# First step of each lane of a GRU from gathered embedding rows, the other steps from a projected table

## What was changed

The first step of each lane no longer reads the projected table. Sixteen gathers take the embedding rows of position 0 straight from the input table, as soon as the indices are computed. TensorE turns them, ScalarE and VectorE split them in a high and a low part as they do with the table's chunks, and three matmuls for each gate multiply them by the input weights. As the state is zero then, the recurrent product of the first step is left out. The four first steps stand behind the projection of the last chunk and ahead of all others; the schedule of the other 49 positions follows, with 98 full steps of lanes 0 and 1, 49 full steps of lane 2 between half steps of lane 3, and 49 half steps alone. The step buffers move to the part of `table_rows` that chunks 21 and 22 used. 784 gathers from the projected table are left. The diff without its declarations:

```diff
@@ -51,24 +51,30 @@
     parts: int
 
 
-def schedule(T):
+def schedule(steps):
 
 
     lanes = [(lane, 0, LANE) for lane in range(LANES)]
     a, b = (3, 0, HALF), (3, HALF, HALF)
-    order = [lanes[0], lanes[1]] * T + [lanes[2], a, lanes[2], b] * (T // 2) + [a, b] * (T - T // 2)
+    order = [lanes[0], lanes[1]] * steps
+    for i in range(steps):
+        order += [lanes[2], (a, b)[i % 2]]
+    order += [b, a] * (steps - 1 - steps // 2) + [b]
 
     def units(g):
-        if g < 2 * T:
+        if g < 2 * steps:
             return 0, 0, False
         return (1, 1, False) if order[g][2] == LANE else (2, 0, True)
 
-    return order, 2 * T, units, [range(0, 4), range(4, 6), range(6, 8)]
+    return order, 2 * steps, units, [range(0, 4), range(4, 6), range(6, 8)]
 
 
 def plan(T, chunks):
 
-    order, split_from, units, groups = schedule(T)
+
+    order, split_from, units, groups = schedule(T - 1)
+    order = [(lane, 0, LANE) for lane in range(LANES)] + order
+    split_from += LANES
     RING = 8
     taken = [0] * (2 * LANES)
     latest = [-1] * (2 * LANES)
@@ -78,9 +84,9 @@
         halves = range(2 * lane + c0 // HALF, 2 * lane + (c0 + width) // HALF)
         t = taken[halves[0]]
         assert all(taken[h] == t for h in halves)
-        slots = [(place + i) % RING for i in range(len(halves))]
-        place += len(halves)
-        freed = max(user[s] for s in slots)
+        slots = [(place + i) % RING for i in range(len(halves))] if t else []
+        place += len(slots)
+        freed = max((user[s] for s in slots), default=-1)
         for s in slots:
             filled[s] += 1
             user[s] = g
@@ -105,12 +111,12 @@
             parts += 1
             b.parts = parts
     for i in range(len(chunks)):
-        blocks[4 * i].vocab = i
+        blocks[LANES + 4 * i].vocab = i
 
 
     unit = 0
     for g, b in enumerate(blocks):
-        front, behind, b.early = units(g)
+        front, behind, b.early = units(g - LANES) if b.t else (0, 0, False)
         b.front, b.behind = range(unit, unit + front), range(unit + front, unit + front + behind)
         unit += front + behind
     assert unit % 2 == 0
@@ -121,7 +127,7 @@
                 parts = blocks[latest[h]].parts if i == 0 else 0
                 for b in blocks:
                     if 2 * len(pairs) in (*b.front, *b.behind):
-                        assert blocks.index(b) > max(latest[h], 4 * len(chunks) - 4)
+                        assert blocks.index(b) > max(latest[h], LANES + 4 * len(chunks) - 4)
                 pairs.append(Pair(2 * h, v0, width, parts))
     assert len(pairs) == 2 * LANES * len(chunks)
     return blocks, pairs, unit // 2
...
@@ -194,10 +201,11 @@
         copy_f = sb("copy_f", [P, 1])
 
 
-        steps_sb = table_rows[:].rearrange("p k n g -> p (k n g)")[:, 0:3 * SETS * LANE].rearrange("p (a b c) -> p a b c", a=3, b=SETS)
+        steps_sb = table_rows[:].rearrange("p k n g -> p (k n g)")[:, TPC * G:TPC * G + 3 * SETS * LANE].rearrange("p (a b c) -> p a b c", a=3, b=SETS)
         r_sb, cand, kept = steps_sb[:, 0], steps_sb[:, 1], steps_sb[:, 2]
         rowsT_hi = state_hi[:, 2:4]
         rowsT_lo = state_lo[:, 2:4]
+        first_rows = logits[:].rearrange("p n v -> p (n v)")[:, 0:NT * H].rearrange("p (n h) -> p n h", n=NT)
         freeze_row = state[0:1, 2, 0:G]
         scratch = logits[:].rearrange("p n v -> p (n v)")
         ids_sb = scratch[:, 0:NT * T].bitcast(I32)
...
@@ -365,22 +373,25 @@
             nc.gpsimd.affine_select(out=ident[:], in_=ident[:].bitcast(F32), compare_op=ALU.not_equal, fill=1.0, base=0,
                                     pattern=[[-1, P]], channel_multiplier=1).then_inc(s_ident, 1)
             if VP > V:
-                nc.gpsimd.memset(embT_hi[:, V:VP].bitcast(F32), 0.0)
-                nc.gpsimd.memset(embT_lo[:, V:VP].bitcast(F32), 0.0)
-            for lane in range(2):
-                nc.gpsimd.memset(state[:, lane], 0.0).then_inc(s_start, 1)
+                nc.gpsimd.memset(embT_hi[:, V:VP].bitcast(F32), 0.0).then_inc(s_zeroed, 1)
+                nc.gpsimd.memset(embT_lo[:, V:VP].bitcast(F32), 0.0).then_inc(s_zeroed, 1)
+
+            pool.wait_ge(s_math, MATH_STEPS)
+            for n in range(NT):
+                nc.gpsimd.indirect_dma_start(
+                    first_rows[:, n], None, emb,
+                    bass.IndirectOffsetOnAxis(ap=first_index[:, n:n + 1], axis=0)).then_inc(s_first, 16)
 
             for k in range(STORES):
                 pool.wait_ge(s_table[k], 16 * stores_of(k, len(CHUNKS)))
             pool.wait_ge(s_freeze_out, 16)
             pool.wait_ge(s_copies, 16)
 
-            pool.wait_ge(s_math, MATH_STEPS)
-            for b in blocks:
+            for b in blocks[LANES:]:
                 for i, slot, n, tile in tiles_of(b):
                     if b.freed >= 0:
                         if i == 0:
-                            pool.wait_ge(s_turned, b.freed + 1)
+                            pool.wait_ge(s_turned, b.freed + 1 - LANES)
                         elif i == 1:
                             pool.wait_ge(s_rec, 2 * b.freed + 3)
                         elif i == 2:
@@ -423,12 +434,26 @@
             transpose_rows(0)
             transpose_rows(1)
             pe.wait_ge(s_w_in_parts, 2)
+            def transpose_first(lane):
+
+                i = len(CHUNKS) + lane
+                if lane == 0:
+                    pe.wait_ge(s_first, 16 * NT)
+                pe.wait_ge(s_rowsT_lo, i - 1)
+                for n in range(TPL):
+                    turned = nc.tensor.transpose(x_ps[:, i % 2, n * P:(n + 1) * P], first_rows[:, lane * TPL + n],
+                                                 ident[:].bitcast(F32))
+                turned.then_inc(s_rowsT_ps, 1)
+
             for i in range(len(CHUNKS)):
                 project(i)
                 if i + 2 < len(CHUNKS):
                     transpose_rows(i + 2)
-
-
+                else:
+                    transpose_first(i + 2 - len(CHUNKS))
+
+            if VP > V:
+                pe.wait_ge(s_zeroed, 3)
             pe.wait_ge(s_small, 16 * 3)
             pe.wait_ge(s_w_rec_parts, 2)
             pe.wait_ge(s_proj_dve, tiles_made(len(CHUNKS))[1])
@@ -456,6 +481,20 @@
             def add_low(bank, low, gate):
                 return nc.tensor.matmul(bank, w_rec_hi[:, gate * H:(gate + 1) * H], low, start=False, stop=True,
                                         skip_group_check=True)
+
+            def first_step(g, b):
+
+                pe.wait_ge(s_rowsT_lo, len(CHUNKS) + g + 1)
+                if g >= SETS:
+                    pe.wait_ge(s_state, g - SETS + 1)
+                high, low = (s[:, b.lane, :] for s in (state_hi, state_lo))
+                for gate, bank, s_done in ((1, r_ps, s_rec), (2, c_ps, s_rec), (0, z_ps, s_z_in)):
+                    cols = slice(gate * H, (gate + 1) * H)
+                    nc.tensor.matmul(bank[:, g % SETS], w_in_hi[:, cols], high, start=True, stop=False)
+                    nc.tensor.matmul(bank[:, g % SETS], w_in_lo[:, cols], high, start=False, stop=False)
+                    nc.tensor.matmul(bank[:, g % SETS], w_in_hi[:, cols], low, start=False, stop=True).then_inc(s_done, 1)
+                if g + 2 < LANES:
+                    transpose_first(g + 2)
 
             def vocabulary(i):
 
@@ -496,10 +535,7 @@
                     pe.wait_ge(s_gather[slot], 16 * 2 * use)
                 pe.wait_ge(s_z, g + 1)
                 add_rows(r_bank, b, 1, True)
-                if b.t == 0:
-                    pe.wait_ge(s_start, 2 if b.lane < 2 else 4)
-                if g >= SETS:
-                    pe.wait_ge(s_state, max(b.prev, g - SETS) + 1)
+                pe.wait_ge(s_state, max(b.prev, g - SETS) + 1)
                 if not b.split:
                     add_state(r_bank, h, 1, False).then_inc(s_rec, 1)
                     add_state(c_bank, h, 2, True).then_inc(s_rec, 1)
@@ -525,7 +561,10 @@
                     unit_beside(w)
 
             for g, b in enumerate(blocks):
-                step(g, b)
+                if b.t == 0:
+                    first_step(g, b)
+                else:
+                    step(g, b)
 
             for u in range(BESIDE, len(pairs)):
                 i, pair = u - BESIDE, pairs[u]
@@ -557,10 +596,20 @@
                             act.wait_ge(s_copies, 16)
                     nc.scalar.copy(table_rows[0:m, i % STORES, j, :], (z_ps, r_ps)[j // 2][0:m, 1, 0:G]).then_inc(s_proj_act, 1)
 
+            def first_high(lane):
+
+                i = len(CHUNKS) + lane
+                act.wait_ge(s_rowsT_ps, i + 1)
+                if lane == 2:
+                    act.wait_ge(s_proj, tiles_made(len(CHUNKS))[0])
+                nc.scalar.copy(state_hi[:, lane], x_ps[:, i % 2]).then_inc(s_rowsT_hi, 1)
+
             table_high(0)
             for i in range(len(CHUNKS)):
                 if i + 1 < len(CHUNKS):
                     table_high(i + 1)
+                else:
```

(57 more changed lines are left out.)

## The computation

```python
V, H, B, T = 12500, 128, 2048, 50          # 2048 sequences of 50 ids; table of V rows
x = emb_table[input_ids]                   # [B, T, H]
xp = x @ kernel + b_i                      # [B, T, 3H]
def step(h, xt):                           # h starts at zero
    rec = h @ rec_kernel + b_r
    z = sigmoid(xz + rz)                   # xz, xr, xh: thirds of xt; rz, rr, rh: thirds of rec
    r = sigmoid(xr + rr)
    hh = tanh(xh + r * rh)
    return z * h + (1 - z) * hh
last = the state at the last position that the mask counts
logits = last @ emb_table.T                # [B, V]
```

## Where the time went without the edit

| | |
|---|---|
| time, median of 3 runs | 1210.09 us (1208.69 to 1210.14) |
| profiled execution, its own time | 1211.6 us |
| its span in the profile | 1209.8 us |
| PE (TensorE) busy | 1069.8 us, 88% |
| DVE (VectorE) busy | 798.7 us, 66% |
| ACT (ScalarE) busy | 693.9 us, 57% |
| POOL (GpSimd) busy | 764.0 us, 63% |
| gathers, L390 | 800, of 953 ns each |
| mean rate to and from device memory | 242 GB/s |

### Its profile

One profiled execution on the slowest core, in us unless ns is written; L12 is line 12 of the kernel. 1 busy time (PEld: TensorE's weight loads), 2 busy tenths in 40 slices (PEclk: granted clock), 3 DMA queues, 4 the chain that ended last, 5 costly groups with the idle time before them and its releaser, 6 DMA issues.

```text
span 1209.8 us, 17546 instructions
## 1 busy us (share of the span) xinstructions
PE 1069.8 (88%) x6031; PEld 806.8 (67%) x6031; DVE 798.7 (66%) x1481; ACT 693.9 (57%) x1203; POOL 764.0 (63%) x812
## 2 busy tenths in 40 slices
PE   7968877777777778778899999999999999999997
PEld 6954444444444444444587888888888888888765
DVE  5645565555555556555777788888888877777544
ACT  4444344444444444444567777777777788888543
POOL 0017777777777777777777777777777777663000
PEclk9989999999999999999999999999999999999999
DMA  8986665666565666566688899989999999997798
GB/s 262 350 315 175 168 175 165 175 167 175 167 175 166 176 166 177 167 174 166 172 273 292 271 294 294 294 295 296 295 295 295 296 306 323 306 307 258 246 344 318
DMA packets 127495, 294.29 MB, mean 243 GB/s; under 512 B 18096, under 2 KB 33456, under 8 KB 127408
## 3 DMA queue, kind: packets, MB, share of 16 engines
q0 software_dynamic: 51200, 157.34, 46.1%
q1 hardware_dynamic: 76208, 135.84, 31.3%
HBM read 171.30 MB, written 121.81 MB: 242 GB/s over the span
## 4 chain that ended last, share of the span: by engine, by line
PE 51%; POOL 29%; issue 11%; DMA 7%; DVE 2%; ACT 0%; SPq 0%; DVEq 0%; ACTq 0%
POOL gathered L390 29%; PE x_ps L473 6%; PE x_ps L474 6%; PE x_ps L475 6%; DMA out_dram<-logits 4%; PE r_ps L440 3%; PE z_ps L453 3%; PE r_ps L453 3%; PE c_ps L440 2%; PE z_ps L440 2%; PE c_ps L457 2%; PE r_ps L454 2%; PE c_ps L453 2%; PE z_ps L454 2%; PE c_ps L454 2%
## 5 line engine op out<-in xcount | busy, mean ns | idle before, releaser
L390 POOL DMA_INDIRECT gathered<-gate_table,index x800 | 762.1, 953 | 339.6 <-issue 209.1
L590 ACT ACTIVATE table_rows<-r_ps,zr_bias 128x512 f32<-128x512 f32 (+1 forms) x250 | 151.1, 605 | 199.7 <-PE r_ps L448 162.2
L723 DVE SCALAR_TENSOR_TENSOR c_ps<-c_ps,bias_sb,table_rows 128x512 f32<-128x512 f32 (+1 forms) x250 | 162.8, 651 | 132.5 <-PE c_ps L448 99.5
L592 ACT ACTIVATE z_ps<-z_ps,zr_bias 128x512 f32<-128x512 f32 (+1 forms) x250 | 144.2, 577 | 184.6 <-PE z_ps L448 143.6
L582 ACT ACTIVATE logits<-x_ps,nan_row 128x512 f32<-128x512 f32 (+1 forms) x325 | 214.4, 678 | 45.4 <-PE x_ps L475 27.8
L728 DVE TENSOR_TENSOR table_rows<-z_ps,state 128x512 f32<-128x512 f32 (+1 forms) x250 | 145.0, 580 | 113.8 <-ACT z_ps L592 113.6
L440 PE MATMUL r_ps<-ident,gathered 128*128 128x128 f32 x800 | 107.7, 248 | 118.3 <-issue 106.3
L732 DVE SCALAR_TENSOR_TENSOR c_ps<-z_ps,table_rows 128x512 f32<-128x512 f32 (+1 forms) x250 | 147.7, 591 | 60.5 <-ACT table_rows L599 60.3
L440 PEld LDWEIGHTS r_ps<-ident,gathered 128*128 128x128 f32 x800 | 84.8, 141 | 137.0 <-issue 129.4
L735 DVE TENSOR_TENSOR state<-table_rows,c_ps 128x512 f32<-128x512 f32 (+1 forms) x250 | 145.2, 581 | 26.1
L599 ACT ACTIVATE table_rows<-c_ps,bias_sb 128x512 f32<-128x512 f32 (+1 forms) x250 | 149.7, 599 | 16.7 <-PE c_ps L440 15.3
(11 more groups left out here) (97 smaller groups left out, 1542.5 us busy)
## 6 DMA issues: line engine op xcount, KB each, us to landing
out_dram<-logits SPq DMA_DIRECT2D x192, 512.0 KB, 4.7
gate_table<-table_rows SPq DMA_DIRECT2D x24, 768.0 KB, 5.2
gathered<-gate_table,index POOLq DMA_INDIRECT x800
emb_rows<-in_L_rec_emb_table_dram SPq DMA_DIRECT2D x48, 256.0 KB, 5.5
out_dram<-logits SPq DMA_DIRECT2D x8, 213.0 KB, 3.8
logits<-in_r_input_ids_dram SPq DMA_DIRECT2D x1, 400.0 KB, 5.1
logits<-in_r_input_mask_dram SPq DMA_DIRECT2D x1, 400.0 KB, 6.5
gate_table<-table_rows SPq DMA_DIRECT2D x2, 192.0 KB, 9.4
```

The lines of the kernel that those rows point to most:

```text
L390: nc.gpsimd.indirect_dma_start(tile_rows(slot, n).bitcast(F32), None, table, bass.IndirectOffsetOnAxis(ap=index[:, tile, b.t:b.t + 1], axi ...
L590: nc.scalar.activation(r, r_bank, ACT.Sigmoid, bias=zr_bias[:, 1:2]).then_inc(s_r, 1)
L723: nc.vector.scalar_tensor_tensor(out=c_bank, in0=c_bank, scalar=bias_sb[:, 1, 2:3], in1=r, op0=ALU.add, op1=ALU.mult).then_inc(s_scaled, 1)
```

## On the chip

New time over old: 1.0047, so close to no change.

The change made the kernel slower by about 0.5%: 1214.4 us median (1213.45 to 1217.97, 9 runs) against 1209.59 us (1207.4 to 1211.11, 10 runs) on the same chip, ratio 1.0047, 95% interval 1.0035 to 1.0059. The profiled execution has a span of 1214.0 us.

What follows compares the result with a forecast made beforehand. Limits in turn: DMA engines during the table, GpSimd's gathers, TensorE, then DMA for output stores. Savings of 20.6 us less 4 and 3.5 us give -13 us, with about 1 us more saved: 1196 us, range 1190 to 1202.

Steps and rivals of the forecast that it cites:

- the price of the sixteen embedding gathers: Table's end: 1 MB in small rows, issued while the DMA engines are full, taken to add 4 us.
- Two steps out of the stretch that GpSimd's gathers pace: Stretch from 83 to 583 us: 2 full steps (8 gathers) fewer, saving 10.0 us.
- One group of a full and a half step and one half-step group out of the stretch that TensorE paces: TensorE stretch: removing these groups saves 7.6 + 3.0 = 10.6 us.
- 1 us more: Lanes 2 and 3: removed first steps used slower float32 matmuls, saving about 1 us more.
- The four new first steps don't stop GpSimd: After the table: four 4.5 us chains, 18 us up to about 97 us; four steps of gathers, 20 us, cover the wait.
- Three pairs of logit units more at the end: End: 6 units move behind the removed steps, 4.7 us, partly filling a gap; taken to add 3.5 us.
- The sum: Whole kernel: -20.6 + 4 + 3.5 = -13 us, and about 1 us more saved.
- The slower outcome that the prediction named: Small gathers delay the table 12 us, chained first steps stop GpSimd 10 us; about 1213 us; chance of slower 0.03.

## Review

### Why the prediction was wrong

**The step that failed: the price of the sixteen embedding gathers.** They were priced by bytes, 1.05 MB at 327 GB/s and a little more, 4 us on the end of the table. The table ended 21.6 us later (first gather from it at 105.23 us in place of 83.65 us). The main cause of the slower kernel is that 1,804 of the 2,048 gathered rows are one and the same: ids beyond the table are clamped to its last row, and these gathers, unlike those from the projected table, have no copies of it to share out. With the row numbers of the sixteen gathers spread, at the same count, size and time of gathers, the kernel took 1196.06 us, ratio 0.9893 (0.9876 to 0.9909), where the change as made has 1.0047 (1.0035 to 1.0059); the first gather from the table started at 87.16 us. The engine time of the gathers fell from 19.9 to 3.0 us of all sixteen engines.

**Nothing else in the change is behind the delay.** The sixteen gathers put alone in the kernel before, their rows unused, made it 21.2 us slower (1229.46 against 1208.29 us); the same with spread rows made it 5.9 us slower (1214.21 us), with 4.5 us at the table. The 4 us of the forecast would have been about right for rows that differ.

**How the delay reaches the table.** The gathers were issued from 38.65 to 58.5 us, while the chunks of the table need the same sixteen DMA engines. From 30 to 85 us the queue of the table's loads and stores moved 12.18 MB in place of 19.33 MB, one load took 26.45 us to land, and TensorE waited for rows for 15.7 us, 11.2 us of it in one piece. The Trainium skill (DMA: Bandwidth & Descriptors, Queues, rings and completion order) says that a DMA engine takes turns between the queues that have work, a packet at a time. The trace agrees as far as it goes: between 30 and 85 us the gathers' packets took 0.62 us each, the other queue's packets kept their length (0.156 us, 0.153 us before), and its work went on beside them at less than two thirds of its rate. What inside the memory makes a shared row slow is not shown by these runs.

**Two steps out of the stretch that GpSimd's gathers pace, forecast at 10.0 us: right.** 392 gathers took 490 us, 1.25 us each. **One group of a full and a half step and one half-step group out of the stretch that TensorE paces, forecast at 10.6 us and 1 us more: about right.** From the first gather to the last update of the state the kernel before took 1127.27 - 83.65 = 1043.6 us, the changed one 1128.99 - 105.23 = 1023.8 us, 19.9 us less in all where 21.6 us were forecast. The groups kept their length, 7.61 and 3.03 us (7.61 and 3.02 us before).

**The four new first steps don't stop GpSimd: right.** In the timeline of the changed kernel their r matmuls start at 101.59, 105.92, 110.28 and 114.63 us, 4.35 us apart (4.5 us were estimated), the first step from the table starts at 117.50 us, and GpSimd issued its gathers on through it every 1.25 us.

**Three pairs of logit units more at the end, forecast at 3.5 us: about right.** From the last update to the end the profiled executions took 82.5 us before and 85.0 us after, 2.5 us more. The size is soft, as the kernels with the old end ranged from 79.4 to 82.5 us and those with the new one from 82.2 to 85.0 us.

**The sum.** +21.6 at the table, -19.9 between, +2.5 at the end is +4.2 us, the difference of the two spans (1214.0 and 1209.8 us). With the 3.5 us that the spread rows cost at the table in place of 21.6 us it is -13.9 us, near the forecast of about -14 us; the kernel with spread rows was 12.2 us faster by medians.

**The slower outcome that the prediction named.** It had the small gathers holding up the table by 12 us, and the first steps stopping GpSimd for another 10 us. The first half was the right place with too small a number and no reason for it; the second did not happen, and that its total of 1213 us lies near the measured 1214.4 us is luck. The chance of 0.03 given to a slower kernel was too low, as the price of the gathers was taken from the rate of the table's large transfers, with no row of a gather of short rows behind it, and the kernel itself had a warning: it adds a partition number to every id beyond the table, to read one of 128 equal copies. When such copies are there, ask what they are for before leaving them.

### What to carry to other kernels

Price a gather by which rows it reads, not by its bytes alone: look at how often the indices of the real inputs repeat, clamped or padded ids first. If many descriptors want one row, keep copies of it and give each partition its own; a gather from another table needs its own copies, or its rows brought in another way. And gathers that are off the critical path still take the DMA engines from the transfers that are on it, so starting them where the engines are free is worth a try; no run here did that.

### What the runs showed of the hardware

The cost of a shared row was not expected. Rows of 512 bytes cost 0.155 us of a DMA engine each with some 88% of them one row, and 0.023 us spread (0.62 and 0.093 us for a packet of four). With rows of 1,536 bytes and one last row of the projected table in place of 128 copies, a row cost 0.183 us in place of 0.088 us, and the kernel took 1459.28 us in place of 1204.28 us. The surcharge, 0.13 us for the short rows and 0.10 us for the long ones, did not grow with the bytes, which speaks for a cost of each row read and not of each byte; the two were measured beside different traffic, so no closer comparison is meant.

The Trainium skill (DMA: Bandwidth & Descriptors, Measured in the section Bandwidth) gives 0.95 us as the busy span of a DMA of 64 KB issued from GpSimd; an estimate from it for sixteen, if none overlap, is 15.2 us. A span is not engine time: in the trace the sixteen gathers of 64 KB took 3.0 us of all engines with spread rows, below that estimate, and 19.9 us with the hot row, above it.

GpSimd's own part in the sixteen gathers didn't change with any of this: each held it for 0.94 us and the next came 1.25 us later. It had issued the last by 58.5 us, but between 60 and 72 us their queue still held 74.0% of the DMA engines:

```profile
q0 software_dynamic: 207, 0.41, 74.0%
```

GpSimd's rows alone do not show the trouble.
